# A graph kernel's edges in two chunks: 448 and 352 columns instead of 352 and 448, with smaller tile rounding

**Profile.** The page is one execution under the profiler, slowest core; times in us unless marked ns, Lnnn a source line. Parts: engine busy times, 40 slices in busy tenths (PEclk is TensorE's granted clock), DMA queues, the critical chain, the costliest instruction groups (busy, mean ns, idle before and its releaser), DMA issues. The chain is left out here.

```text
span 2234.9 us, 27232 instructions
## 1 busy us (share of the span) xinstructions
PE 1573.9 (70%) x6303; PEld 838.9 (38%) x6303; DVE 1518.3 (68%) x4295; ACT 721.1 (32%) x2020; POOL 1056.0 (47%) x1037
## 2 busy tenths in 40 slices
PE   2363887444477777766565557888747499999997
PEld 2351332110022222223222224444436266666665
DVE  8978999899988888877665656555457144444444
ACT  1243998000077777720000001111036122222221
POOL 2001000777777766667777777777705311111111
PEclk8677999555599999975555556766555599999999
DMA  4117000333333322463333334444745512222310
GB/s 141 38 57 299 12 0 0 97 92 90 90 99 104 97 81 78 79 99 98 104 106 101 103 104 130 127 126 121 94 110 202 163 48 87 94 92 95 96 49 5
DMA packets 89940, 212.70 MB, mean 95 GB/s; under 512 B 20882, under 2 KB 50104, under 8 KB 86848
## 3 DMA queue, kind: packets, MB, share of 16 engines
q0 software_dynamic: 52656, 140.17, 23.9%
q1 hardware_dynamic: 35496, 70.56, 9.4%
q10 hardware_dynamic: 1680, 0.67, 0.1%
HBM read 166.08 MB, written 49.89 MB: 97 GB/s over the span
## 5 line engine op out<-in xcount | busy, mean ns | idle before, releaser
L398 POOL DMA_INDIRECT G<-xn_parts,idx x448 | 455.0, 1016 | 339.6 <-DVE srcl L876 165.1
L804 DVE TENSOR_TENSOR XA<-XA,bank 128x257 f32 x896 | 375.3, 419 | 333.6 <-PE bank L587 302.0
L479 ACT ACTIVATE LV<-LH,v 125x128 f16<-125x128 f16 x1490 | 449.5, 387 | 340.4 <-DVE LH L1003 309.3
L398 POOL DMA_INDIRECT w<-xn_parts,idx x448 | 459.2, 1025 | 136.5 <-issue 136.5
L566 PE MATMUL bank<-HT,LV 125*128 125x496 f16 (+1 forms) x1600 | 401.4, 359 | 141.9 <-ACT LV L479 66.8
L586 PE MATMUL bank<-G,S 128*128 128x257 f16 x448 | 159.1, 355 | 199.2 <-DMA G<-xn_parts,idx 166.5
L1520 POOL DMA_INDIRECT out<-ob,tok x64 | 66.7, 1042 | 402.3 <-DVE ob L1506 399.6
L586 PE MATMUL bank<-w,S 128*128 128x257 f16 x448 | 158.8, 355 | 135.1 <-DMA w<-xn_parts,idx 118.7
L566 PEld LDWEIGHTS bank<-HT,LV 125*128 125x128 f16 x1600 | 117.6, 98 | 361.4 <-ACT LV L479 187.1
L1444 PE MATMUL bank<-w,ht 128*117 128x256 f32 (+1 forms) x1024 | 223.7, 379 | 0.0
L1433 PE MATMUL bank<-xt,w 128*128 128x468 f32 (+1 forms) x512 | 215.6, 580 | 0.8 <-ACT xt L1458 0.8
(11 more groups left out here) (223 smaller groups left out, 2073.9 us busy)
## 6 DMA issues: line engine op xcount, KB each, us to landing
w<-f SPq DMA_DIRECT2D x16, 1024.0 KB, 7.4
expert_rows<-G SPq DMA_DIRECT2D x7, 2048.0 KB, 19.4
xb<-expert_rows SPq DMA_DIRECT2D x8, 1028.0 KB, 11.9
xb<-expert_rows SPq DMA_DIRECT2D x8, 939.7 KB
G<-xn_parts,idx POOLq DMA_INDIRECT x448, 2.8
w<-xn_parts,idx POOLq DMA_INDIRECT x448, 2.8
XA<-x SPq DMA_DIRECT2D x6, 1024.0 KB, 5.6
xn_parts<-G POOLq DMA_DIRECT2D x12, 512.0 KB, 3.7
```

The costliest lines, as they stand in the source:

```text
L398: pool.indirect_dma_start(g[:, o:o + 2 * D], None, tab, bass.IndirectOffsetOnAxis(ap=idx[:, t:t + 1], axis=0)).then_inc(s_g[t % RING], 16)
L479: ins = act.activation(LV[0:EP, (2 * q + n) * P:(2 * q + n + 1) * P], LH[0:EP, q * P:(q + 1) * P], ACT.Copy, scale=v[0:EP, ds(col, 1)])
L804: v.tensor_tensor(XA[:, ds(o, AGW)], XA[:, ds(o, AGW)], psA[t % AR][:, 0:AGW], ALU.add).then_inc(s_ev, 1)
```

**Old kernel.**

| what | us |
|---|---|
| time, median of 3 (lowest to highest) | 2238.36 (2236.62 to 2239.11) |
| the profiled execution's own time, and its span | 2236.5, 2234.9 |
| first and last ScalarE value of the two sorts (first chunk begins at) | 206.1 |
| first and second end of decode begin (indices of a chunk ready) | 390.3, 974.2 |
| first and last gather's start | 391.6, 1616.8 |
| first and last tile's add on VectorE | 395.2, 1637.1 |
| key-value step's last write | 1356.6 |
| VectorE busy in 411.0 to 600.0, 1100.0 to 1300.0 | 175.34 of 189, 122.20 of 200 |
| GpSimd busy in the same two stretches | 148.78 of 189 (133 instructions), 152.16 of 200 (158) |
| TensorE busy in 1380.0 to 1500.0, its granted clock | 99.81 of 120, 0.72 |

**Reference program.**

```python
N, E, D = 6250, 100000, 256
xn = _layernorm(x)                                   # (6250, 256)
agg = segment_sum(xn[src], dst, num_segments=N)      # as _L0_gnn_ref has it: the mean over a node's edges
x = x + (xn @ W1.T + b1 + mean @ W2.T + b2) + mix(xn)     # mix: k^T v of eight heads, then q (k^T v) + xn
x = x + ffn(_layernorm(x))                           # eight experts, one per token, capacity 977
```

**Patch.** The chunks swap sizes: 448 columns first, 352 second. Tile counts are rounded to 8 (`SB`) instead of 16 (`GR`), which gives 488 and 392 tiles: 880 in all instead of 896. In the second chunk, the heads run at 12 tiles a group (their six matmuls a group in the last two tiles instead of the last six), from tile 16 on; the key-value step stands at tile 220 instead of 288, and own products come at 3 tiles a block (first part at the first, second part at the second).

```diff
-    for cols in (352, 448):
+    for cols in (448, 352):
         tiles = (cols * EP + NB * (P - 1)) // P
-        tiles = -(-tiles // GR) * GR
+        tiles = -(-tiles // SB) * SB
...
-HEAD0, KV_AT = 1, 1 + NB // HD + 1
+HS, OS = 12, 3
+HEAD0 = GR
+KV_AT = HEAD0 + HS * (NB // HD + 1)
 OWN0 = KV_AT
...  (TensorE, second chunk)
-            if HEAD0 <= g < KV_AT and s >= 10:
-                m, pieces = g - HEAD0, (HD if g - HEAD0 < NB // HD else 1) * 2
-                if s == 10:
+            m, s = (u - HEAD0) // HS, (u - HEAD0) % HS
+            if HEAD0 <= u < KV_AT and s >= HS - 2:
+                pieces = (HD if m < NB // HD else 1) * 2
+                if s == HS - 2:
                     pe.wait_ge(s_kn, m + 1)
-                products(m, range(min(s - 10, pieces), min(s - 9, pieces)), pieces - 1)
-            if OWN0 <= g and s % 2 == 0 and (g - OWN0) * LD + s // 4 < NB:
-                own((g - OWN0) * LD + s // 4, s % 4)
+                half = pieces // 2
+                products(m, range(0, half) if s == HS - 2 else range(half, pieces), pieces - 1)
+            b, s = (u - OWN0) // OS, (u - OWN0) % OS
+            if OWN0 <= u and s < 2 and b < NB:
+                own(b, s)
...  (VectorE, second chunk)
-            if HEAD0 <= g < KV_AT and s < 10:
-                heads(g - HEAD0, s, HD if g - HEAD0 < NB // HD else 1)
-            b = (g - OWN0) * LD + s // 4 - 1
-            if OWN0 <= g and s % 4 == 0 and 0 <= b < NB:
+            m, s = (u - HEAD0) // HS, (u - HEAD0) % HS
+            if HEAD0 <= u < KV_AT and s < HS - 2:
+                heads(m, s, HD if m < NB // HD else 1)
+            b, s = (u - OWN0) // OS - 1, (u - OWN0) % OS
+            if OWN0 <= u and s == 0 and 0 <= b < NB:
                 own(b)
```

More of the change, by code:

```diff
@@ L79 @@
 COLS0, COLS1 = CHUNKS[0][1], CHUNKS[1][1]
-HEAD0, KV_AT = 1, 1 + NB // HD + 1
+HS, OS = 12, 3
+HEAD0 = GR
+KV_AT = HEAD0 + HS * (NB // HD + 1)
 OWN0 = KV_AT
-assert len(CHUNKS) == 2 and OWN0 + NB // LD + 1 <= CHUNKS[1][3] // GR and NB % LD == 1 and COLS1 % LB == 0
+assert len(CHUNKS) == 2 and OWN0 + OS * NB < CHUNKS[1][3] and NB % LD == 1 and COLS1 % LB == 0
 def side_plan():
@@ L655, in _ @@
         for t in range(T0, TILES):
-            g, s = (t - T0) // GR, (t - T0) % GR
-            if g == KV_AT and s == 0:
+            u = t - T0
+            if u == KV_AT:
                 for h in range(2):
@@ L790, in tile @@
         def tile(t):
-            if t % GR == 0:
+            if (t if t < T0 else t - T0) % GR == 0:
+                many = min(GR, (T0 if t < T0 else TILES) - t)
                 offsets[:] = nc.values_load_multi_w_load_instructions(
-                    buck[0:1, t:t + GR], engines=[mybir.EngineType.DVE], min_val=0, max_val=(NB - 1) * RW,
+                    buck[0:1, t:t + many], engines=[mybir.EngineType.DVE], min_val=0, max_val=(NB - 1) * RW,
                     skip_runtime_bounds_check_because="the place step clamps the tiles' blocks to NB - 1")[1]
@@ L802, in tile @@
                 v.wait_ge(s_ev, t)
-            o = offsets[t % GR]
+            o = offsets[(t if t < T0 else t - T0) % GR]
             v.tensor_tensor(XA[:, ds(o, AGW)], XA[:, ds(o, AGW)], psA[t % AR][:, 0:AGW], ALU.add).then_inc(s_ev, 1)
```

**Outcome.** New time over old: 1.0087, so slower.

| what | before | after |
|---|---|---|
| time, median (lowest to highest) | 2238.74 (2236.62 to 2240.2) | 2258.06 (2256.52 to 2259.3) |
| ratio, 95% interval | | 1.0087 (1.0069 to 1.0104) |
| span of the profiled execution | 2234.9 | 2257.7 |
| first ScalarE value of the first sort | 206.1 | 227.2 |
| first gather | 391.6 | 473.5 |

The change makes the kernel 0.9% slower; the interval leaves out 1. Between the medians lie 19.3 us, between the spans of the two profiled executions 22.8, and the traces divide these 22.8 exactly: the counts and ranks take 21.1 us more, the first sort 60.8 more (with its decode and the first issue, 246.3 instead of 185.5), the stretch of gathers (first to last gather's start) 49.8 less (1175.4 instead of 1225.2), the drain behind it (from there to the last add's start) 7.8 less, and the rest 1.5 less.

What follows compares the result with a forecast made beforehand. The prediction took VectorE's work before the first gather, then GpSimd's issue of 896 gathers, to set the time. It added 88 us ahead and took 68 back, 20 us more: 2258 us, range 2240 to 2278.

Steps and rivals of the forecast that it cites:

- The work ahead grows by 88 us: Before the first gather: sort 50 us, tile one-hot 20, ranks and counts 10 and 11 more, about 88 in all.
- Ranks and counts: First chunk, before its sort: on 448 columns the running sum adds 10 us, masked copy, masks and counts another 11.
- The feared way out: Ahead of the first gather: the layer norm's waits absorb the rank's 21 us; part of the strongest way to the other side.
- The widening of the tile one-hot: In the first chunk's sort: from 400 to 488 columns, 448 columns at 44 ns more add 20 us.
- The waits for a free slot go, 35 us: Gather stretch: 182 waits hold about 39 us over the usual 0.3 us; less first-chunk side work per tile removes about 35.
- Sixteen tiles fewer, 21 us: Gather stretch: sixteen tiles fewer at about 1.3 us each give back 21 us.
- The gathers issue faster by 5 us, as VectorE has less to do beside them: Gather stretch: less VectorE work beside the gathers speeds their issue by perhaps 5 us.
- The drain shortens by 7 us: Behind the last gather: fewer padding tiles shorten the drain of 20 us by about 7.
- The shorter cadence still fits: Second chunk: the shorter own-product cadence still fits under the gathers, with TensorE close to full; no time was added.
- The way to a faster kernel that the prediction named: Layer norm's waits absorb 21 us, gathers run at 1.25 us a tile without waits: about 2225 us; chance of faster 0.10.

**Why the prediction was right, and where its terms were off.**

The main cause: 96 columns more of the first chunk's counts, ranks and sort run on VectorE before any gather can start, which costs 82 us (first gather at 473.5 instead of 391.6 us), while the gathers behind them get only 58 us shorter, drain included. With the order alone put back the kernel took 2217.74 instead of 2258.06 us; of these two the one with 448 first starts its gathers 82.9 us later, and their stretch is only 38.5 us shorter (1175.4 instead of 1213.9).

- *The work ahead grows by 88 us.* It grew by 82. Ranks and counts were forecast at 21 and took 21.1: the first sorted value came at 227.2 instead of 206.1 us. The feared way out, that waits of the layer norm would swallow this, did not happen. The 96 columns of sort at 0.52 us are 50 us. The widening of the tile one-hot was mis-sized: 20 us forecast for 448 columns, about 10 measured (0.547 us a column instead of 0.523). It was taken from the second chunk's one-hot, a different line, as 362 - 314 ns for 96 columns more; the same line at 488 columns took 341 ns, 27 more than at 400, and the second chunk's line took 340 at 392 columns.
- *The waits for a free slot go, 35 us.* They went, 38.8 us: 39.4 above the usual issue before, 0.6 after. Why they go was shown by runs: doubling the second chunk's running sum, 49 instructions, cost 62 us with 352 columns first (2217.74 to 2279.38) and nothing clear of the noise with 448 first (2257.98 beside 2258.06; 6 us by the ratios to the kernel before). With 352 first VectorE paces the first chunk's gathers, with 448 first GpSimd does. With 400 and 400 columns the waits were gone already (1.5 us), so the last 48 columns moved bought no more of them: that kernel took 2223.71 us.
- *Sixteen tiles fewer, 21 us.* A gather's median 0.95 us and 0.3 of issue make 20 us; with the 7 us of the drain, below, the rounding was forecast to bring 28. It brought 17 in the new order (2274.8 us with 896 tiles, 2258.06 with 880). In the old order, at 16 tiles a group and 4 a block, it brought 22 (2237.03 to 2214.7), of which 11.6 lie in the stretch of gathers. The term was too large because the gathers that are left ran longer, which is the next step.
- *The gathers issue faster by 5 us, as VectorE has less to do beside them.* This step failed, in its sign. The time of all gathers above 0.947 us apiece was 65.7 us before (914.2 busy for 896) and 75.0 after (908.4 for 880), 9 us more. While the second chunk's side work ran, a gather did get shorter (1055 to 1041 ns at the mean), and of the gathers over 1.05 us those that lay mostly on its masked copies fell from 38 to 11. But the largest group of long gathers lies on VectorE's one-hot builds of eight tiles, of which there are 112 before and 110 after: gathers that overlapped one and ran over 1.05 us were 79 before and 109 after. With the new order and 896 tiles the time above 0.947 us was 64 us, with the old order and 880 tiles 73 and 74: the rise goes with the tile counts rounded to 8, not with the order. (All six kernels of 880 tiles showed 67 to 82 us, both of 896 tiles 64 to 66.) Why it does is open; each figure is of one execution.
- *The drain shortens by 7 us.* It did, by 7.8: 20.3 to 12.5 us from the last gather's start to the last add's. The fewer padding tiles, which were given as its reason, are a part of it: with the new order and cadence but all 896 tiles it was 15.0 already.
- *The shorter cadence still fits.* It does: 2217.74 us with it and 2214.7 without it, in the old order. In the changed kernel TensorE was busy 163.0 of 190 us under the own products (1425 to 1615), and the waits for a slot stayed at the usual gap.

Two misses cancel, 6 us too much ahead of the gathers and 10 too much back behind them. That the forecast of 2258 was met so closely is in part luck.

The way to a faster kernel that the prediction named, about 2225 us, does not add up: with the ranks' 21 us hidden, 880 tiles at 1.25 us (1100 instead of 1225 us) and 7 us off the drain, its own figures give 2238 + 67 - 125 - 7, about 2173 us. Neither condition came true: the counts and ranks took 21.1 us more in full, and a tile took 1.34 us (1175.4 over 880).

How a collision looks, in the second chunk of the kernel after, behind a gather that begins beside a reduction with one input (start, us, engine, instruction):

```profile
1251.67 0.95 DVE L1039 TENSOR_REDUCE hs<-XA 128x24 f32<-128x768 f32 x1
1252.43 0.95 POOL L400 DMA_INDIRECT G<-xn_parts,idx  x1 [0.30 <-issue]
...
1254.82 1.22 DVE L789 TENSOR_TENSOR S<-iota,srcl 128x1024 f16<-128x1024 f16 x1
1255.65 1.20 POOL L400 DMA_INDIRECT G<-xn_parts,idx  x1 [0.30 <-issue]
...
1263.20 0.95 DVE L1060 TENSOR_TENSOR work<-work,hr 128x768 f32<-128x768 f32 x1
1263.42 1.55 POOL L400 DMA_INDIRECT G<-xn_parts,idx  x1 [0.30 <-issue]
```

The two gathers that begin while an instruction with two inputs runs take 1.20 and 1.55 us instead of 0.95. It is not so each time: of 111 gathers that began during a one-hot build in this kernel, 86 ran over 1.05 us; of 30 that began during a reduction of this kind, none did. The Trainium skill, "GPSIMD Engine Reference", section "1. Specifications", says that GpSimd shares its SBUF interfaces with VectorE and that instructions with two SBUF inputs, or in a two-port mode, contend for them. The one-hot build and the multiply above have two such inputs and the reduction has one, so the trace agrees. Of the 164 gathers over 1.05 us in the kernel after, 65 lie mostly on a one-hot build.

**What to carry to other kernels.**

When one chunk's preparation hides behind another chunk's transfers, a larger exposed first chunk pays only as far as waits behind it go away. Of those tried, 352 columns first took 2217.74 us with its waits, 400 took 2223.71 and 448 took 2258.06; a smaller first chunk was not run. Before moving work ahead of a stretch, look at who paces that stretch: the waits above the pacing engine's usual gap are about what the move can bring back, and here that was 39 us against 82. A change of several parts is best timed part by part: here the rounding brought 17 to 22 us, the cadence nothing clear of the noise, and the order took 40.

**What the runs showed that was not expected.**

Slack came suddenly: the waits for a free slot above the usual issue were 40.8 us with 352 columns first, 1.5 with 400 and 0.6 with 448.

The last gathers land slowly. From 1560 to 1640 us of the kernel before, the median from issue to landing was 9.1 and 8.2 us for the two buffers, where 2.8 is the median over all gathers; the chunk's last tiles are padding there. It grows gather by gather: over the last 35 or so to 20.1 us in the kernel before, over the last 20 or so to 11.7 in the kernel after, and the drain (20.3 and 12.5 us) is nearly all this last landing. That these gather one row many times over is a possible reason which no run tested.
